# ScalarE's two blocks of one-hots in layer 0 go one place later, behind one more stage copy

## The chip, the cores and the metric

The kernel runs on one core of a Trainium2 chip. The metric is the device time of one execution in microseconds (us), the median over the runs shown.

## What is computed

Two graph layers over 12,500 nodes with 64 features and 212,500 edges, sorted by target (`dst`). Cut to what matters:

```python
# layer 0
agg = segment_sum(x[src], dst, 12500)
x = layernorm(x + relu((x + agg) @ W1 + b1) @ W2 + b2)
# layer 1
messages = gelu(concat([x[src], edge_attr]) @ W_msg + b_msg)
agg = segment_sum(messages, dst, 12500)
x = layernorm(x + gelu(((1 + eps) * x + agg) @ W_upd + b_upd))
```

The change is in layer 0, in the part that fetches `x[src]` for half of the edges.

## The kernel before

Edges come in tiles of 128 and groups of 8 tiles: 208 groups a layer. A **half step** (`half_step0(j)`, once on each engine, j from 0 to 103) handles two groups. From group 16 on (j = 8), every even group is a gathered one: GpSimd fetches its rows of x by eight indirect DMAs (line 650). Every odd group is a **picked** one: its rows are assembled by TensorE, with m = j - 8.

How a picked group is made. SyncE loads a block `slots` of node rows that earlier work has put in order in DRAM; GpSimd gathers two tiles of list rows (line 665). For each half of the group (four tiles, number hh = 2m or 2m + 1):

- TensorE spreads the edges' codes over all partitions (`spread_codes`, line 1524), into one PSUM bank, `code_ps`.
- VectorE compares them with the partition number: the one-hot of rank 0 (`rank_onehots`, line 1128).
- ScalarE makes the two other one-hots (`list_onehot`, lines 732, 734, 740, 741): |code - number| twice out of the bank, then relu(1 - that) twice. It waits for VectorE's first.
- TensorE multiplies the one-hots with `slots` and `list_rows` in two parts (`pick_rows`, lines 1546 and 1550), summing into `pick_ps`. The half 2m is picked early in the half step, 2m + 1 late; the one-hots of half 2m + 2 are made in the half step ahead of its use.
- ScalarE copies the finished `pick_ps` to SBUF (`copy_picked`, line 765). TensorE sums it into its targets at the start of the next half step (`sum_rows(g - 1)`, line 1458), and VectorE adds these sums to the accumulator (`add_group`, line 981). Only then may the next sum be made.

Between all this the half step prepares the slots of a later **slab** (8 half steps) by **hops**. A hop is two matmuls (line 1503) into one of two PSUM banks; ScalarE copies it to `stage` as bf16 (`stage_hops`, line 758), SyncE stores it. Hop n + 2 may start only when the copy of hop n is done. Every second hop needs a new block of slot one-hots, from `spread_row_no` on TensorE (line 1485) and `slot_onehot` on VectorE (line 1114). A slab has 50 hops, dealt out as 7, 6, 7, 6, 7, 6, 7 and 4 to its half steps, and within one to eight **turns**, 0 to 7, the same on all engines:

```python
turns_of = TURNS - 3 if slab_ends(j) else TURNS
return all_of[len(all_of) * turn // turns_of:len(all_of) * (turn + 1) // turns_of]
```

Seven hops give one in each of the turns 1 to 7 (even j), six leave turns 0 and 4 without one (odd j). 88 half steps from j = 8 on have both hops and picked groups; the last eight have no hops.

Also in the half steps: a **node turn** of one pair of node blocks. For even j `up` on TensorE, `hidden0` (the relu, line 769) on ScalarE, `out0` (line 1598) on TensorE, `center` on VectorE, `root` on ScalarE. For odd j `scale0` on VectorE, `x1_t` on TensorE (line 1605), `keep_x1` on ScalarE (lines 784 to 788), `message_rows` on TensorE. And the preparation of the lists: `count_ranks` (line 1562), `take_ranks` and `mark_bins` (1046, 1039), for odd j `make_codes` (line 1086, the costly one) and `sum_lists` (lines 1582 and 1586).

The order on each engine is the order in which the code writes it. TensorE's half step (line 1624) reads, with h1 to h7 for the hops of turns 1 to 7, and less the small parts: sum of the picked group before, spread codes 2m + 1, h1, up, pick 2m part 0, h2, pick 2m part 1, h3, (x1_t), sum of the gathered group, spread codes 2m + 2, h4, out0, h5, pick 2m + 1 part 0, h6, (message_rows), pick 2m + 1 part 1, h7, (sum_lists). ScalarE's is `half_step0` at line 790, with copies c1 to c7 of these hops.

Of the kernel before, what the change touches and what calls it, by code (L numbers as in the profile page):

```python
# [40 lines left out]
def gnn_kernel(nc, x, src, dst, edge_attr, w1, b1, w2, b2, w_msg, b_msg, w_upd, b_upd, eps, out):  # L41
# [105 lines left out]
    def hops_at(j, turn):  # L147

        all_of = hops_of(j)
        turns_of = TURNS - 3 if slab_ends(j) else TURNS  # L150
        return all_of[len(all_of) * turn // turns_of:len(all_of) * (turn + 1) // turns_of]
# [24 lines left out]
    with ExitStack() as ctx:  # L176
# [268 lines left out]
        def node_turn(step):  # L445

            return (step - LAG, step * STEP - 3, 1) if step >= LAG else None

        def stores_of(b, n):

            return (n - b + STAGES - 1) // STAGES
# [254 lines left out]
        def _(act):  # L706
# [18 lines left out]
            def list_onehot(n, hh):  # L725

                s, b = L[n], hh % SLOTS
                act.wait_ge(s.rank_pick, hh + 1)
                if hh >= 1:
                    act.wait_ge(s.list_pick, hh)  # L730
                if n == 0:
                    nc.scalar.activation(away_1[:, :], code_ps[0:BINS, :], ACT.Abs, bias=part_col[0:BINS, 1:2], scale=-1.0
                                         ).then_inc(rank_away, 1)
                nc.scalar.activation(away[:, :], code_ps, ACT.Abs, bias=part_1[:, 0:1]).then_inc(s.list_away, 1)  # L734
                act.wait_ge(s.list_away, hh + 1)
                if hh >= SLOTS:
                    act.wait_ge(s.picked, hh - SLOTS + 1)
                if n == 0:
                    act.wait_ge(rank_away, hh + 1)
                    nc.scalar.activation(pick[0:BINS, b, 1, :], away_1[:, :], ACT.Relu, bias=iota_n[0:BINS, 1:2], scale=-1.0)  # L740
                nc.scalar.activation(pick[:, b, RANKS, :], away[:, :], ACT.Relu, bias=iota_n[:, 1:2], scale=-1.0  # L741
                                     ).then_inc(s.list_pick, 1)

            def stage_hops(n, j, turn):

                s = L[n]
                for at in hops_at(j, turn):
                    chunk, part = at // HOPS, at % HOPS
                    b = chunk % STAGES
                    act.wait_ge(s.hop, at + 1)  # L750
                    if part == 0:
                        if chunk >= STAGES:
                            act.wait_ge(s.stored[b], 16 * (chunk // STAGES))
                        elif n == 0:
                            act.wait_ge(x_split_step, 5 * x_chunks)
                        else:
                            act.wait_ge(L[0].stored[b], 16 * stores_of(b, n_slabs * hops))
                    nc.scalar.copy(stage[:, b, part * hop_f:(part + 1) * hop_f], hop_ps[n][at % 2]).then_inc(s.staged, 1)  # L758

            def copy_picked(m):  # L760
                s, e = L[0], m % SLOTS
                act.wait_ge(s.picked, 2 * m + 2)
                if m >= SLOTS:
                    act.wait_ge(s.summed, group_of_e(m - SLOTS) + 1)
                nc.scalar.copy(picked[:, e, :], pick_ps).then_inc(copied, 1)  # L765
# [5 lines left out]
            def hidden0(s, j, n):  # L771
                hidden(s, ACT.Relu, b1_col[:, 0:1], j, n)
# [4 lines left out]
            def root(s, j, n):  # L777
                act.wait_ge(s.step, NORM * j + 5)
                nc.scalar.activation(std[:, 0:2 * n], var[:, 0:2 * n], ACT.Sqrt, bias=ln_eps[:, 0:1], scale=1.0 / d
                                     ).then_inc(s.std_ready, 1)  # L780

            def keep_x1(s, j, n):
                act.wait_ge(s.x1_t, j + 1)
                nc.scalar.copy(x1t[:, 0:n * P], wide_ps[:, 0:n * P])
                act.wait_ge(eps_made, 1)
                nc.scalar.activation(nodes_of(j, n), wide_ps[:, 0:n * P], ACT.Copy, scale=one_eps[:, 0:1]
                                     ).then_inc(s.x1t_ready, 1)
                nc.scalar.copy(nodes[:, bass.ds(j * P, n * P)], x1[:, 0:n * P]).then_inc(s.acc_set, 1)

            def half_step0(j):  # L790
                m = j - lead
                turn = node_turn(j // 2)
                for k in (0, 1):
                    stage_hops(0, j, k)
                if m >= 0:
                    list_onehot(0, 2 * m + 1)
                if turn and j % 2 == 0:
                    hidden0(N[0], turn[0], turn[2])
                for k in (2, 3):
                    stage_hops(0, j, k)  # L800
                if turn and j % 2 == 1:
                    keep_x1(N[0], turn[0], turn[2])
                stage_hops(0, j, 4)
                if 0 <= m + 1 < n_e:
                    list_onehot(0, 2 * m + 2)
                for k in (5, 6):
                    stage_hops(0, j, k)
                if m >= 0:
                    copy_picked(m)
                stage_hops(0, j, 7)  # L810
                if turn and j % 2 == 0:
                    root(N[0], turn[0], turn[2])

            for j in range(halves):
                half_step0(j)
# [1028 lines left out]
```

## Time and profile before

| | |
|---|---|
| median of 3 runs | 2976.49 us (2966.21 to 2978.78) |
| the profiled execution | 2985.03 us, span 2983.2 us |
| busy over the span | TensorE 2291.7 us (77%), VectorE 2070.6 (69%), ScalarE 1724.6 (58%), GpSimd 2110.5 (71%) |
| granted TensorE clock, mean | 0.871 of full speed |
| layer 0, half steps 8 and on | about 210 to 1470 us from the span's start |
| layer 1 | about 1500 us to the end |

The profile is one execution. Busy shares are means over stages; "idle before, released by" at a row says how long its engine stood still before that instruction, and whose work ended that. Where a wait is for two things, the later one is named.

### The profile page before, as it was taken

The page shows a single profiled execution, that of the slowest core. Times are in us where ns is not written, and L with a number is a line of the kernel's source. Part 1 is how long each engine was busy: PE and PEld are TensorE (multiplying, and loading weights), DVE is VectorE, ACT ScalarE, POOL GpSimd, SP SyncE. Part 2 cuts the span into 40 slices and gives each one's busy share as a digit, 9 for nine tenths or more (in the row PEclk, how much of TensorE's full clock was granted, in tenths as well). Part 3 has the DMA queues.
Part 4 walks back from the last instruction along what each step waited for, and adds up shares of the span by engine and source line. Part 5 has one row for each costly group of instructions (what it writes and reads, how often), then busy time and mean ns, then how long its engine had stood idle before and what let it go on. Part 6 is the DMA issues. An engine that isn't in the chain of part 4 may idle for free.

```text
span 2983.2 us, 84499 instructions
## 1 busy us (share of the span) xinstructions
PE 2291.7 (77%) x31810; PEld 2065.0 (69%) x31810; DVE 2070.6 (69%) x4538; ACT 1724.6 (58%) x3309; POOL 2110.5 (71%) x2188
## 2 busy tenths in 40 slices
PE   3457777788877877877525788888888888888887
PEld 3347777777777777766524678777777778787876
DVE  7668888888888888875413566666666666666655
ACT  1026666666666666666412466666666666666665
POOL 6677777777777777777457777766667667666774
PEclk7578888988889888898766899999999999999999
DMA  4235555555555555555333577676677667676773
GB/s 119 99 88 127 127 130 127 130 133 125 131 122 128 138 125 126 129 134 121 71 105 77 144 162 172 155 160 159 157 162 161 156 158 166 152 163 156 162 159 83
DMA packets 714681, 402.72 MB, mean 135 GB/s; under 512 B 573425, under 2 KB 678589, under 8 KB 714030
## 3 DMA queue, kind: packets, MB, share of 16 engines
q1 hardware_dynamic: 644648, 319.56, 41.8%
q0 software_dynamic: 69632, 77.73, 13.8%
q8 instruction: 262, 4.29, 0.6%
q14 instruction: 139, 1.14, 0.1%
HBM read 263.09 MB, written 133.99 MB: 133 GB/s over the span
## 4 chain that ended last, share of the span: by engine, by line
PE 44%; DVE 23%; ACT 13%; issue 10%; DMA 4%; POOL 4%; DVEq 1%; SPq 0%; ACTq 0%; POOLq 0%
PE psum L1458 21%; PE psum L1723 6%; DVE pick L1131 5%; ACT away L734 4%; ACT stage L758 4%; POOL rows L650 4%; DVE pick L1128 3%; PE psum L1503 3%; PE psum L1546 3%; DMA shared<-in_edge_attr 3%; DVE in_list L1086 3%; DVE onehot L967 2%; PE psum L1524 2%; DVE slot_pick L1114 2%; PE psum L1485 2%
## 5 line engine op out<-in xcount | busy, mean ns | idle before, releaser
L650 POOL DMA_INDIRECT rows<-in_x,src_idx x896 | 894.6, 998 | 299.0 <-issue 266.2
L650 POOL DMA_INDIRECT rows<-msg_table,src_idx x896 | 848.4, 947 | 321.6 <-issue 272.2
L758 ACT CAST stage<-psum 128x384 bf16<-128x384 f32 x1200 | 536.7, 477 | 601.0 <-PE psum L1503 589.0
L1503 PE MATMUL psum<-table,slot_pick 125*128 125x192 bf16 x2400 | 410.7, 254 | 292.3 <-ACT stage L758 206.7
L1458 PE MATMUL psum<-onehot,shared 128*64 128x96 f32 x4852 | 593.0, 289 | 45.2 <-ACT shared L765 39.5
L1458 PEld LDWEIGHTS psum<-onehot,shared 128*64 128x64 f32 x4852 | 528.6, 167 | 92.2 <-ACT shared L765 50.0
L1114 DVE TENSOR_SCALAR slot_pick<-psum,part_col 125x512 bf16<-125x512 f32 x600 | 446.5, 744 | 98.3 <-PE psum L1485 96.1
L981 DVE TENSOR_TENSOR acc<-acc,psum 64x48 f32 x832 | 165.3, 199 | 465.0 <-PE psum L1458 452.2
L1546 PE MATMUL psum<-slots,pick 100*128 100x64 bf16 x9216 | 475.6, 194 | 3.6 <-issue 1.4
L734 ACT ACTIVATE away<-psum,part 128x512 f32<-128x512 f32 x384 | 262.8, 684 | 292.8 <-DVE pick L1131 292.7
L1546 PEld LDWEIGHTS psum<-slots,pick 100*128 100x128 bf16 x9216 | 423.4, 99 | 9.8 <-issue 2.6
L1503 PEld LDWEIGHTS psum<-table,slot_pick 125*128 125x128 bf16 x2400 | 180.5, 101 | 348.4 <-DVE slot_pick L1114 162.0
L967 DVE TENSOR_TENSOR onehot<-psum,dst_loc 128x768 f32<-128x768 f32 x416 | 394.5, 948 | 3.0 <-issue 1.0
L1550 PE MATMUL psum<-list_rows,pick 128*128 128x64 bf16 x4608 | 394.0, 194 | 0.0
L1723 PE MATMUL psum<-wedge_diag,shared 128*128 128x128 f32 x1664 | 261.1, 306 | 77.9 <-ACT shared L828 70.7
L1723 PEld LDWEIGHTS psum<-wedge_diag,shared 128*128 128x128 f32 x1664 | 226.4, 211 | 95.0 <-ACT shared L828 87.1
L665 POOL DMA_INDIRECT list_rows<-msg_parts,list_idx x192 | 181.5, 945 | 140.6 <-PE psum L1550 95.2
L741 ACT ACTIVATE pick<-away,iota_n 128x512 bf16<-128x512 f32 x384 | 274.2, 714 | 6.3
L1485 PE MATMUL psum<-slot_row,ident_b 100*128 100x128 bf16 x2400 | 243.0, 225 | 7.6 <-DVE slot_row L1106 7.6
L1550 PEld LDWEIGHTS psum<-list_rows,pick 128*128 128x128 bf16 x4608 | 247.5, 99 | 0.0
L665 POOL DMA_INDIRECT list_rows<-x_parts,list_idx x192 | 183.4, 955 | 80.9 <-issue 52.8
L1131 DVE TENSOR_TENSOR pick<-psum,part_col 100x1024 bf16<-100x1024 f32 x192 | 235.2, 1225 | 6.3 <-issue 0.3
(148 smaller groups left out, 3348.2 us busy)
## 6 DMA issues: line engine op xcount, KB each, us to landing
slot_rows<-stage SPq DMA_DIRECT2D x600, 192.0 KB
slots<-slot_rows SPq DMA_DIRECT2D x192, 600.0 KB
shared<-in_edge_attr SPq DMA_DIRECT2D x207, 256.0 KB
rows<-in_x,src_idx POOLq DMA_INDIRECT x896
rows<-msg_table,src_idx POOLq DMA_INDIRECT x896
x_parts<-table SPq DMA_DIRECT2D x1, 4687.5 KB
table<-msg_parts SPq DMA_DIRECT2D x1, 4687.5 KB
msg_parts<-shared SPq DMA_DIRECT2D x47, 96.0 KB
```

The lines of the kernel that those rows point to most:

```text
L650: pool.indirect_dma_start(out=rows[:, h, k * d:(k + 1) * d], out_offset=None, in_=from_table, in_offset=bass.IndirectOffsetOnAxis(ap=src_i ...
L665: pool.indirect_dma_start(out=list_rows[:, e, k, :], out_offset=None, in_=from_parts, in_offset=bass.IndirectOffsetOnAxis(ap=list_idx[:, 2 ...
L734: nc.scalar.activation(away[:, :], code_ps, ACT.Abs, bias=part_1[:, 0:1]).then_inc(s.list_away, 1)
L758: nc.scalar.copy(stage[:, b, part * hop_f:(part + 1) * hop_f], hop_ps[n][at % 2]).then_inc(s.staged, 1)
L967: nc.vector.tensor_tensor(onehot[:, h, :, :], iota_ps.rearrange("p (a n) -> p a n", a=1).to_broadcast([P, GROUP, WINDOW]), dst_loc[:, g * ...
L1114: nc.vector.tensor_scalar(slot_pick[:, b, :], row_no_ps[0:ROWS, :], part_col[0:ROWS, 0:1], None, ALU.is_equal).then_inc(s.slot_pick, 1)
L1131: nc.vector.tensor_tensor(pick[0:BINS, b, 0:RANKS, :], code_ps[0:BINS, :].rearrange("p (a e) -> p a e", a=1).to_broadcast([BINS, RANKS, LI ...
L1458: last = nc.tensor.matmul(sums_ps, of_tile(k), onehot[:, g % SLOTS, k, :], start=k == 0, stop=k == k_last)
L1503: last = nc.tensor.matmul(hop_ps[n][at % 2][:, i * d3:(i + 1) * d3], slot_pick[:, chunk % SLOTS, c * SLOT:(c + 1) * SLOT], table[:, chunk ...
L1546: nc.tensor.matmul(to, pick[0:BINS, b, r, edges], slots[:, e, t * RANKS + r, k * d:(k + 1) * d], start=fresh and i == r == k == 0, stop=Fa ...
L1550: last = nc.tensor.matmul(to, pick[:, b, RANKS, edges], list_rows[:, m % ROWS_AHEAD, hh % 2, k * d:(k + 1) * d], start=False, stop=k == PA ...
L1723: last = nc.tensor.matmul(to[:, k * P:(k + 1) * P], eat[:, h, k * P:(k + 1) * P], wedge_diag[:, :], start=alone_in_bank or k == 0, stop=al ...
```

## The change

On ScalarE, in layer 0 alone, `list_onehot(0, 2m + 1)` stood behind the copies of turns 0 and 1 and now stands behind those of 0 to 2; `list_onehot(0, 2m + 2)` stood behind turn 4's and now stands behind turn 5's. `hidden0` keeps its place behind the first of these blocks, and `keep_x1` its place ahead of turn 4. Nothing is added or removed, and no other engine's order is touched.

```diff
             def half_step0(j):
                 m = j - lead
                 turn = node_turn(j // 2)
-                for k in (0, 1):
+                for k in (0, 1, 2):
                     stage_hops(0, j, k)
                 if m >= 0:
                     list_onehot(0, 2 * m + 1)
                 if turn and j % 2 == 0:
                     hidden0(N[0], turn[0], turn[2])
-                for k in (2, 3):
-                    stage_hops(0, j, k)
+                stage_hops(0, j, 3)
                 if turn and j % 2 == 1:
                     keep_x1(N[0], turn[0], turn[2])
-                stage_hops(0, j, 4)
+                for k in (4, 5):
+                    stage_hops(0, j, k)
                 if 0 <= m + 1 < n_e:
                     list_onehot(0, 2 * m + 2)
-                for k in (5, 6):
-                    stage_hops(0, j, k)
+                stage_hops(0, j, 6)
                 if m >= 0:
                     copy_picked(m)
                 stage_hops(0, j, 7)
```

ScalarE, first part of an even half step with seven hops (L758 is a stage copy, the four lines 732 to 741 one block of one-hots, L769 `hidden0`; `l0_slot_rows_picked` is the signal of a hop). Before:

```order
L758 CAST stage<-psum 128x384 [waits l0_slot_rows_picked]
L732 ACTIVATE shared<-psum,part_col 100x512 [waits l0_list_onehots_made,l0_rank_onehots_made]
L734 ACTIVATE away<-psum,part_1 128x512
L740 ACTIVATE pick<-shared,iota_n 100x512 [waits rank_1_distances_made,l0_halves_picked,l0_list_distances_made]
L741 ACTIVATE pick<-away,iota_n 128x512
L769 ACTIVATE hid<-psum,b1_col 128x128 [waits n0_up_done]
L758 CAST stage<-psum 128x384 [waits l0_slot_rows_stored1,l0_slot_rows_picked]
```

and now:

```order
L758 CAST stage<-psum 128x384 [waits l0_slot_rows_picked]
L758 CAST stage<-psum 128x384 [waits l0_slot_rows_stored1,l0_slot_rows_picked]
L732 ACTIVATE shared<-psum,part_col 100x512 [waits l0_list_onehots_made,l0_rank_onehots_made]
L734 ACTIVATE away<-psum,part_1 128x512
L740 ACTIVATE pick<-shared,iota_n 100x512 [waits rank_1_distances_made,l0_halves_picked,l0_list_distances_made]
L741 ACTIVATE pick<-away,iota_n 128x512
L769 ACTIVATE hid<-psum,b1_col 128x128 [waits n0_up_done]
```

The copy c2, with its wait for hop h2, moved ahead of the block; the block and `hidden0` behind it follow it.

ScalarE, second part of the same half step, from c4 to L765, which is `copy_picked`. Before:

```order
L758 CAST stage<-psum 128x384 [waits l0_slot_rows_stored2,l0_slot_rows_picked]
L732 ACTIVATE shared<-psum,part_col 100x512 [waits l0_list_onehots_made,l0_rank_onehots_made]
L734 ACTIVATE away<-psum,part_1 128x512
L740 ACTIVATE pick<-shared,iota_n 100x512 [waits rank_1_distances_made,l0_halves_picked,l0_list_distances_made]
L741 ACTIVATE pick<-away,iota_n 128x512
L758 CAST stage<-psum 128x384 [waits l0_slot_rows_picked]
L758 CAST stage<-psum 128x384 [waits l0_slot_rows_stored3,l0_slot_rows_picked]
L765 COPY shared<-psum 128x512 [waits l0_group_summed,l0_halves_picked]
```

and now:

```order
L758 CAST stage<-psum 128x384 [waits l0_slot_rows_stored2,l0_slot_rows_picked]
L758 CAST stage<-psum 128x384 [waits l0_slot_rows_picked]
L732 ACTIVATE shared<-psum,part_col 100x512 [waits l0_list_onehots_made,l0_rank_onehots_made]
L734 ACTIVATE away<-psum,part_1 128x512
L740 ACTIVATE pick<-shared,iota_n 100x512 [waits rank_1_distances_made,l0_halves_picked,l0_list_distances_made]
L741 ACTIVATE pick<-away,iota_n 128x512
L758 CAST stage<-psum 128x384 [waits l0_slot_rows_stored3,l0_slot_rows_picked]
L765 COPY shared<-psum 128x512 [waits l0_group_summed,l0_halves_picked]
```

The copy c5 moved ahead of the block, c6 and `copy_picked` still stand behind it.

## Rows read from the trace of the kernel before

**Rows 1.** Stretch 300 to 1300: busy us (instructions) of PE, PEld, DVE, ACT, POOL.
```profile
300.00:1300.00 1000.00, 799.59 (x12118) 722.63 (x12116) 876.13 (x2237) 661.21 (x1343) 744.93 (x764) 0.89 0.52 128
```

**Rows 2.** Who waited for whom, 300 to 1300 us: us in total, times, longest.
```profile
PE psum L1503 <- ACT stage L758: 75.2, 52, 2.1
...
POOL list_rows L665 <- PE psum L1550: 28.1, 20, 2.9
...
PE psum L1458 <- ACT shared L765: 14.2, 38, 0.5
```

**Rows 3.** ScalarE in an even half step: start, us, what [idle before, released by].
```profile
841.22 0.48 ACT L758 CAST stage<-psum 128x384 bf16<-128x384 f32 x1 [5.13 <-PE psum L1503]
841.69 0.69 ACT L732 ACTIVATE shared<-psum,part_col 100x512 f32<-100x512 f32 x1
842.27 0.68 ACT L734 ACTIVATE away<-psum,part 128x512 f32<-128x512 f32 x1
...
844.23 0.35 ACT L769 ACTIVATE hid<-psum,b_col 128x128 f32<-128x128 f32 x1
844.48 0.84 ACT L758 CAST stage<-psum 128x384 bf16<-128x384 f32 x2
846.02 0.48 ACT L758 CAST stage<-psum 128x384 bf16<-128x384 f32 x1 [0.69 <-PE psum L1503]
846.86 0.69 ACT L732 ACTIVATE shared<-psum,part_col 100x512 f32<-100x512 f32 x1 [0.36 <-DVE pick L1128]
...
849.39 0.84 ACT L758 CAST stage<-psum 128x384 bf16<-128x384 f32 x2
850.12 0.60 ACT L765 COPY shared<-psum 128x512 f32<-128x512 f32 x1
```

**Rows 4.** TensorE in the same half step: h2, codes, out0, h5, h6, h7, the sum.
```profile
842.75 0.35 PE L1503 MATMUL psum<-table,slot_pick 125*128 125x192 bf16 x2
...
845.42 0.40 PE L1524 MATMUL psum<-ident_b,codes 128*128 128x128 bf16 x4
...
846.22 0.38 PE L1598 MATMUL psum<-w_diag,hid 128*128 128x128 f32 x2
846.44 0.33 PE L1503 MATMUL psum<-table,slot_pick 125*128 125x192 bf16 x2
...
847.54 0.34 PE L1503 MATMUL psum<-table,slot_pick 125*128 125x192 bf16 x2 [0.24 <-DVE slot_pick L1114]
...
849.91 0.34 PE L1503 MATMUL psum<-table,slot_pick 125*128 125x192 bf16 x2 [1.06 <-ACT stage L758]
850.77 1.53 PE L1458 MATMUL psum<-onehot,shared 128*64 128x96 f32 x16 [0.53 <-ACT shared L765]
```

**Rows 5.** VectorE around the end of that half step.
```profile
846.07 0.75 DVE L1128 TENSOR_SCALAR pick<-psum,part_col 100x512 bf16<-100x512 f32 x1
...
851.86 0.56 DVE L1039 TENSOR_TENSOR in_bin<-iota_n,row_bin 128x400 bf16<-128x400 f32 x1
852.45 0.41 DVE L981 TENSOR_TENSOR acc<-acc,psum 64x48 f32 x2
```

**Rows 6.** Odd half step whose last hop waits for ScalarE: ScalarE, VectorE, TensorE.
```profile
805.56 0.69 ACT L732 ACTIVATE shared<-psum,part_col 100x512 f32<-100x512 f32 x1 [1.16 <-DVE pick L1128]
...
805.90 2.58 DVE L1086 TENSOR_TENSOR in_list<-iota_n,list_at 128x512 bf16<-128x512 f32 x4
...
808.62 0.50 PE L1503 MATMUL psum<-table,slot_pick 125*128 125x192 bf16 x2 [2.09 <-ACT stage L758]
808.91 0.61 PE L1582 MATMUL psum<-row_bin,in_list 128*128 128x2 bf16 x16
```

**Rows 7.** TensorE, last hop of another odd half step, behind VectorE.
```profile
835.23 0.34 PE L1503 MATMUL psum<-table,slot_pick 125*128 125x192 bf16 x2 [2.81 <-DVE slot_pick L1114]
```

**Rows 8.** TensorE, the picked group's sum behind two even half steps.
```profile
797.50 1.53 PE L1458 MATMUL psum<-onehot,shared 128*64 128x96 f32 x16 [0.53 <-ACT shared L765]
...
876.65 2.61 PE L1458 MATMUL psum<-onehot,shared 128*64 128x96 f32 x16 [0.22 <-ACT shared L765]
```

## The prediction

> **What bounds the kernel now.** I read the busy times of the stretch of layer 0 that the change touches first. VectorE is busy 876 us of 1000, TensorE 800, ScalarE 661 [rows 1]. GpSimd's indirect DMAs leave it little room, yet it waits 28.1 us for TensorE's picks [rows 2], so it runs ahead and does not set the pace. No engine is full, so the time hangs on who waits for whom at the seams.
>
> The list of waits says more [rows 2]. TensorE's largest is for a stage copy, 75.2 us in 52 waits: a hop that may not start because ScalarE's copy of the hop two before it stands behind a block of one-hots. That is what the change goes for. But in the same list there are 38 waits of TensorE for `copy_picked` [rows 2], and 38 is the number of even half steps in these 1000 us (from the sum at 797.50 to that at 850.77 are four half steps [rows 4, 8], 13.3 us each). So in every even half step a second wait on ScalarE stands right behind the first.
>
> The timeline of one even half step shows both. h7 starts at 849.91 after 1.06 us of waiting for c5, and the picked group's sum at 850.77, after 0.53 us of waiting for `copy_picked` [rows 4]. On ScalarE the second block of one-hots starts at 846.86, when VectorE's is done, then c5 and c6 from 849.39 and `copy_picked` at 850.12, done 850.72 [rows 3]. The sum feeds VectorE's add at 852.45; VectorE had finished its own work at 851.86 + 0.56 = 852.42 [rows 5]. So at this seam two chains end together: VectorE's own work, and ScalarE's one-hots, copies, TensorE's sum. What makes ScalarE's chain shorter gains nothing there; what makes it longer costs nearly all of it. This tie is what the forecast rests on.
>
> **The change, part by part, in the even half step.** The durations are those of rows 3 and 4, and an engine starts some 0.03 us after its releaser (850.72 to 850.77 and less).
>
> 1. *c2 ahead of the first block.* The block now waits for h2, which stands on TensorE behind a part of the picks and ends at 842.75 + 0.35 = 843.10. c2 starts 843.13 and the block 0.47 later (c1 to block: 841.22 to 841.69), at 843.60 and not 841.69. It takes 2.54 us (to 844.23) and ends at 846.14, where it ended at 844.23: 1.91 us later.
> 2. *Who waits for this block.* The codes of half 2m + 2 overwrite the bank that its first two operations read: those end at 843.60 + 0.58 + 0.68 = 844.86, TensorE gets there at 845.42. Free, with half a microsecond left. The pick that uses the block comes after h5. Free. Behind the block stand `hidden0` and c3, and they are not free. The relu is done at 846.14 + 0.35 = 846.49; out0 was at 846.22 and goes to 846.52. c3 starts 0.25 behind the relu's start, at 846.39, done 846.87; h5 needs it, and goes from 846.44 to 846.90 [rows 3, 4].
> 3. *c5 ahead of the second block.* h5 ends at 847.23, its copy runs 847.26 to 847.73, and the block starts at 847.73 instead of 846.86. VectorE's one-hot has been ready since 846.07 + 0.75 = 846.82 [rows 5]; the block now waits for a hop instead. It ends 2.53 us later, at 850.26, one stage copy (0.36) and not two (0.73) follows, then `copy_picked` (0.60): done 851.22, against 850.72.
> 4. *The stall of h7.* c5 is done at 847.73, h7 never waits again. But behind it stands the sum, which now waits until 851.25: **0.48 us later than before**. The 1.06 us are not gained, they join the wait for `copy_picked`. VectorE's add moves from 852.45 to 852.93, less the few hundredths for which VectorE was itself the later: 0.45 us.
>
> In this seam nothing absorbs it afterwards: VectorE goes from the add into its next one-hot without a gap. The other even half steps have the same orders; I take 0.45 for each of 44, **+20 us**, with 0.3 as the lower end (where TensorE reaches h2 early, the first block was held by VectorE anyway) and 0.55 as the upper.
>
> *Odd half steps.* Three of four do not change: the last hop waits up to 2.81 us for slot one-hots that VectorE makes only behind its `in_list` work [rows 7], or there is no such hop, and TensorE's list sums wait for `in_list` itself; ScalarE's 0.4 us more or less lie beside that. In the fourth kind the last hop waits 2.09 us for c5, with list sums right behind it [rows 6]. Here h5 comes early and c5 fits into ScalarE's wait for VectorE (1.16 us [rows 6]). The hop is then free at once, and the list sums start when `in_list` ends, 805.90 + 2.58 = 808.48, plus 0.03, and not 808.91: 0.4 us gained, once a slab, 11 times: **-4 us**.
>
> *The clock.* TensorE's sum takes 1.53 us at 2.4 GHz and 2.61 at 1.2 [rows 8]: after an idle stretch of some two microseconds the clock is granted at either level. Half steps like rows 4's, with 1.06 + 0.53 us of idle, had 1.53 in all 21 in the trace, two of which are shown. The other even kind, where the two waits make about two microseconds, had the slow value in 8 of 22, such as the one at 876.65. Once the waits join to two microseconds everywhere, the first kind may go the way of the second: 8 more slow sums at 1.08 us are +9 us, none is 0. I take half, **+4 us**, and keep 0 and 21 x 1.08 = 23 for the range. The Trainium skill (TensorE: Matmul & The Clock Gate, section on a second failure mode) says that short idle gaps between groups of matmuls let the clock swing between its levels. By that rule this term would be the full +9 and the time 3002; the rows say only that it can go either way.
>
> *Elsewhere.* The very first block, in half step 7, goes behind one more copy, once: under 3 us. SyncE's stores wait for stage copies that move by under 2 us, and no wait of TensorE for slots shows in this stretch. GpSimd gets slack. Layer 1 is not touched.
>
> Sum: 20 - 4 + 4 = +20 us. Against the profiled execution that is 2985 + 20 = 3005; it lies 8.5 us above the median, so for the median **2997 us**. About 0.5% (15 us) is what a measurement of this kernel can tell from no change.
>
> **Rivals.**
> - *c5 fits into the gap in the even half steps too.* Then the block starts as before, one stage copy has left the way to `copy_picked`, and each even seam gains 0.36 us (0.73 - 0.36), the fourth odd kind its 0.4: 44 x 0.36 + 4 = 20 us, **2956**. It decides at one point: c3 must be done before h5 is due, 846.44, and h5 copied by 846.82. With the first block ending at 846.14 and relu and c3 behind it I get 846.87, so half a microsecond speaks against it, and VectorE's tie caps the gain. A page goes further: the Trainium skill (Perfetto Trace Analysis, Optimization Strategy) says to find the gaps of the engine that matters and make what it waits for start sooner. By it the 75.2 us per 1000 [rows 2] are the prize: 88 us over the 88 half steps of 13.3 us, so 2889. The row of `copy_picked` waits speaks against that. Together 0.10.
> - *No measurable change.* The seam costs 0.3 us, or VectorE had a little slack, the clock stays: 13 - 6 = +7 us, **2984**. For it: the smaller kinds of rows; against: the tie in rows 5. 0.30.
> - *The clock falls everywhere.* 36 of 44 sums, all but the 8 that are slow already, at 1.08 more: +39 on the 16, **3032**. Against: the second kind shows only 8 of 22. 0.08, within the slower cases.
>
> **How the numbers follow.** The forecast has 0.52, the clock case 0.08, so slower by over 0.5% is 0.60; no measurable change 0.30; faster 0.10. The range leaves out the faster case and the top of the clock case: from 2976, the lower end of the seam cost less the scatter of the runs, to 3022, with 23 us of clock on the seam's 20.
>
> **What would show each step.** In the profile after: TensorE's waits for stage copies nearly gone from the hops; its waits for `copy_picked` about 2 us each in the even half steps instead of 0.2 to 0.5; the second block of one-hots released by TensorE's hop, not by VectorE; even half steps longer by 0.4 to 0.5 us, the fourth odd kind shorter by 0.4. It is wrong if `copy_picked` ends at the old distance from the previous sum or earlier, or if VectorE shows idle time in front of its add without the half steps growing.

## The result, and the profile after

The change takes 2985.2 us against 2974.65 us, medians of 20 runs each: ratio 1.0031, 95% interval 1.0017 to 1.0045. A second set of runs of the same code (below) gave 1.0036 (1.0016 to 1.0056). So the kernel is slower by about 11 us. The forecast was 2997, slower by over 0.5%; the time lies inside the range of 2976 to 3022 and the sign is right, but the effect is about half of what was forecast, and falls under the bound of 0.5%.

The profiled execution took 2998.06 us (span 2996.2, granted clock 0.867), the longest of its 20. It stands 13 us above the profiled execution of before, where the medians differ by 11.

The same stretch of the kernel after, busy us of each engine as in [rows 1]:

```profile
300.00:1300.00 1000.00, 805.84 (x11952) 721.80 (x11949) 866.16 (x2205) 647.84 (x1324) 735.16 (x754) 0.87 0.50 126
```

Every engine did a little less of its fixed work in these 1000 us, VectorE 866 where it had 876. TensorE is busier (806 for 800) with fewer instructions (11,952 for 12,118), because more of its work ran at 1.2 GHz: the granted clock is 0.87 of full speed where it was 0.89. Who waited for whom in that stretch (us in total, times, longest):

```profile
ACT stage L758 <- PE psum L1502: 336.0, 174, 6.3
...
PE psum L1457 <- ACT shared L765: 72.9, 37, 2.1
...
DVE acc L980 <- PE psum L1457: 69.3, 122, 1.6
...
PE psum L1502 <- DVE slot_pick L1113: 54.1, 22, 3.0
POOL list_rows L665 <- PE psum L1549: 41.8, 24, 3.5
```

(Lines behind 806 are one lower than before, the code is one line shorter.) TensorE's largest wait of before, a hop for a stage copy with 75.2 us in 52 waits [rows 2], is gone from the list. In its place stands the wait of the sum for `copy_picked`: 72.9 us in 37 waits, where it was 14.2 in 38. Of the 75.2, 56.3 stood in even half steps, 70.5 together with the 14.2; in their place stand the 72.9. The other 18.8 stood in odd half steps, where TensorE now waits for `in_list` instead.

The half step that answers to the one of [rows 3, 4], ScalarE:

```profile
847.70 0.48 ACT L758 CAST stage<-psum 128x384 bf16<-128x384 f32 x1 [3.92 <-PE psum L1502]
849.31 0.48 ACT L758 CAST stage<-psum 128x384 bf16<-128x384 f32 x1 [1.13 <-PE psum L1502]
849.69 0.69 ACT L732 ACTIVATE shared<-psum,part_col 100x512 f32<-100x512 f32 x1
...
852.23 0.35 ACT L769 ACTIVATE hid<-psum,b_col 128x128 f32<-128x128 f32 x1
852.48 1.38 ACT L758 CAST stage<-psum 128x384 bf16<-128x384 f32 x3
853.75 0.69 ACT L732 ACTIVATE shared<-psum,part_col 100x512 f32<-100x512 f32 x1
...
856.30 0.45 ACT L758 CAST stage<-psum 128x384 bf16<-128x384 f32 x1
856.66 0.58 ACT L765 COPY shared<-psum 128x512 f32<-128x512 f32 x1
```

c2 waits for h2, and the block follows 0.38 us behind it. c3, c4 and c5 run in one group, and the second block starts behind c5, with no wait for VectorE ahead of it. TensorE:

```profile
848.94 0.33 PE L1502 MATMUL psum<-table,slot_pick 125*128 125x192 bf16 x2
...
850.13 1.53 PE L1457 MATMUL psum<-onehot,rows 128*64 128x96 f32 x16
...
852.63 0.49 PE L1597 MATMUL psum<-w_diag,hid 128*128 128x128 f32 x2
853.00 0.34 PE L1502 MATMUL psum<-table,slot_pick 125*128 125x192 bf16 x2
...
857.29 1.53 PE L1457 MATMUL psum<-onehot,shared 128*64 128x96 f32 x16 [2.11 <-ACT shared L765]
```

and VectorE's add of that sum (against the last row of [rows 5], which had no wait):

```profile
858.97 0.41 DVE L980 TENSOR_TENSOR acc<-acc,psum 64x48 f32 x2 [0.37 <-PE psum L1457]
```

The picked sum waits 2.11 us for `copy_picked`, and VectorE 0.37 us for the sum. From the start of the gathered sum (850.13) to the start of the picked one it is 7.16 us. I call this distance the **even seam**. Before it was 6.82 here (the gathered sum of that half step started at 843.95) and in nearly all even half steps. What lies between a picked sum's start and the next gathered sum's I call the **head**.

Taken from TensorE's timeline for some 80 half steps, the means of the two profiled executions, in us, are:

| | before | after | second set of the change |
|---|---|---|---|
| even seam (4 of 8) | 6.83 | 7.12 | 7.09 |
| seam of the fourth odd kind (1 of 8) | 7.99 | 7.17 | 7.22 |
| seam of the other odd ones (3 of 8) | 8.51 | 8.65 | 8.66 |
| head behind an even half step (4 of 8) | 5.06 | 5.29 | 5.33 |
| head behind an odd half step (4 of 8) | 6.18 | 6.16 | 6.08 |
| eight half steps | 105.82 | 107.38 | 107.23 |
| picked sums behind an even half step over 1.6 us, of 40 | 7 | 19 | 21 |
| picked sums behind an odd half step over 1.6 us, of 40 | 40 | 38 | 36 |

A picked sum takes 1.53 us at 2.4 GHz; over 1.6 us, some or all of it ran at 1.2 GHz, and I call it slow. (Some expectations below give 17, 35, 16 and 18 of 40; the traces have 19, 40, 18 and 20.)

Over the 80 half steps from the first picked sum on, that is 1056.5 us before and 1072.5 after (+16); all the rest of the program differs by -3. By the medians the whole is +11, so about 2 us of the 13 belong to these two executions and not to the change.

One split of the +16 needs no model. In all 40 even seams, before and after, the granted clock is 0.99 or more (1.00 in the two above, 843.95 to 850.77 and 850.13 to 857.29). Their +0.29 us each is therefore the order of the work alone. The growth in the heads is another matter: it goes with the slow sums.

### The profile page after: what moved, and what is told of

Read it like the earlier page. It is cut to its first block, busy times and chain, and to the rows that moved or that the text cites. A ratio compares the mean times of both kernels' runs of the same rounds, so it can differ in the third digit from the quotient of the medians.

```text
span 2996.2 us, 84499 instructions
## 1 busy us (share of the span) xinstructions
PE 2308.0 (77%) x31810; PEld 2072.7 (69%) x31810; DVE 2071.4 (69%) x4538; ACT 1719.6 (57%) x3309; POOL 2109.6 (70%) x2188
## 4 chain that ended last, share of the span: by engine, by line
PE 47%; DVE 18%; ACT 15%; issue 11%; POOL 4%; DMA 3%; SPq 1%; DVEq 1%; ACTq 0%; POOLq 0%
PE psum L1457 21%; PE psum L1722 6%; DVE pick L1130 5%; ACT away L734 4%; PE psum L1502 4%; POOL rows L650 4%; ACT stage L758 3%; DVE in_list L1085 3%; PE psum L1545 3%; PE psum L1523 3%; ACT pick L741 2%; ACT shared L732 2%; DVE pick L1127 2%; PE psum L1484 2%; DMA shared<-in_edge_attr 2%
## 5 line engine op out<-in xcount | busy, mean ns | idle before, releaser
L758 ACT CAST stage<-psum 128x384 bf16<-128x384 f32 x1200 | 548.9, 477 | 681.3 <-PE psum L1502 675.5
L1545 PE MATMUL psum<-slots,pick 100*128 100x64 bf16 x9216 | 482.6, 196 | 2.8 <-issue 2.1
L1545 PEld LDWEIGHTS psum<-slots,pick 100*128 100x128 bf16 x9216 | 429.7, 100 | 9.6 <-issue 3.3
```

Of the source, the lines that this page charges most:

```text
L1545: nc.tensor.matmul(to, pick[0:BINS, b, r, edges], slots[:, e, t * RANKS + r, k * d:(k + 1) * d], start=fresh and i == r == k == 0, stop=Fa ...
```

## The experiments

Every kernel below was timed beside the kernel before on the same chip. Ratios are to it, with 95% intervals; about 0.2% can be told apart.

### Which of the two moves costs

Theory: the first move (c2 ahead of the block) delays relu, c3 and h5; the second (c5 ahead) then makes the block wait for h5. The rival: each costs by itself. First the first move alone, against before:

```diff
-                for k in (0, 1):
+                for k in (0, 1, 2):
                     stage_hops(0, j, k)
...
-                for k in (2, 3):
-                    stage_hops(0, j, k)
+                stage_hops(0, j, 3)
```

> Only the first block of one-hots moves (behind c2); the second stays behind c4. Theory 1 (ScalarE's chain from h2 to copy_picked is what got longer, as the trace of the change shows it: an even half step has 7.1 to 7.2 us from the gathered sum to the picked sum instead of 6.8): this move alone pushes hidden0, c3 and c4 late and with them the second block by about 0.2 us, so 7.0 us in the even half steps and some +8 us (44 x 0.2) in all; no odd half step gains, the hop's wait of 2.09 us stays. Theory 2 (the loss comes from the second move, which puts a hop's copy ahead of a block that VectorE had released): no change, within 3 us. Theory 3 (the loss is TensorE's clock, because the two waits join): the waits do not join here, no change.

Measured: 1.0037 (1.0015 to 1.0060). The even seam is 6.97, the hops' waits for stage copies stay at 66.5 us in 46 waits. The seam is what theory 1 said and the time a little more (+12 us), but only 44 x 0.14 = 6 us of it are even seams. The three other odd seams grew from 8.51 to 8.84, 11 us over 33 of them, though the order was expected to cost nothing there. That part goes with the clock: one such seam took 8.27 us at a granted clock of 1.00 before (353.11 to 361.38) and 9.34 at 0.85 in this run (350.17 to 359.51), with 2.81 and 2.86 us of waits on TensorE. The slow picked sums behind even half steps stayed at 7 of 40, so that count does not show all of the low clock. Then the second move alone:

```diff
-                stage_hops(0, j, 4)
+                for k in (4, 5):
+                    stage_hops(0, j, k)
                 if 0 <= m + 1 < n_e:
                     list_onehot(0, 2 * m + 2)
-                for k in (5, 6):
-                    stage_hops(0, j, k)
+                stage_hops(0, j, 6)
```

> Only the second block moves (behind c5); the first stays behind c1. Theory 1: h5 is not late, c5 costs the block 0.3 us and takes 0.37 off behind it, so the even half steps keep 6.8 us between the sums; the fourth odd kind gets shorter from 8.0 to about 7.2 us, as in the trace of the change, 11 times: -9 us, faster by 0.3%. Theory 2 (this move is the loss): +10 us or more. Theory 3 (clock): the two waits join to about two microseconds as in the full change, more picked sums at 2.6 us, +5 to +10 us on top of what else happens.

Measured: 0.9956 (0.9936 to 0.9976), 2960.07 us, **faster by 13 us** by the ratio. The two do not add up: +0.37% and -0.44% would be -0.07%, and together they are +0.31 to +0.36%. ScalarE's timeline of this kernel shows why:

```profile
836.29 0.48 ACT L758 CAST stage<-psum 128x384 bf16<-128x384 f32 x1 [0.82 <-PE psum L1503]
837.08 0.48 ACT L758 CAST stage<-psum 128x384 bf16<-128x384 f32 x1 [0.30 <-PE psum L1503]
837.45 0.69 ACT L732 ACTIVATE shared<-psum,part_col 100x512 f32<-100x512 f32 x1
...
840.35 0.59 ACT L765 COPY shared<-psum 128x512 f32<-128x512 f32 x1
```

The block starts 0.37 us behind c5's start, and `copy_picked` 2.90 us behind the block, where it was 850.12 - 846.86 = 3.26 [rows 3]. In the place where ScalarE waited for VectorE's one-hot it now copies c5. That is the mechanism of the prediction's first rival, and it holds for the second move as long as c3 is early. Its gain of 0.36 us in each even seam does not: TensorE waits 1.70 us ahead of the sum, where it was 1.06 + 0.53 in two pieces [rows 4]:

```profile
834.23 1.53 PE L1458 MATMUL psum<-onehot,rows 128*64 128x96 f32 x16
...
840.99 1.53 PE L1458 MATMUL psum<-onehot,shared 128*64 128x96 f32 x16 [1.70 <-ACT shared L765]
```

The seam here is 6.76; its mean over all even half steps is 6.75, for 6.83. Per eight half steps the gain of about 1.25 us is 4 x 0.08 in the even seams, 0.92 in the fourth odd kind (7.07), 4 x 0.14 in the odd heads, less 3 x 0.13 in the other odd seams and 4 x 0.04 in the even heads.

The unchanged change once more, in another set, to know how well the small ratio holds:

> The change as it is, again, beside the double dose and the combination. Even half steps 7.0 to 7.2 us between the sums, the fourth odd kind 7.0 to 7.4, +0.1 to +0.5%. In its trace the slow picked sums may fall on other half steps than in the first trace (17 of 40 behind even ones there).

Measured: 1.0036 (1.0016 to 1.0056), 2989.12 us; seams as in the table above.

### By which way the first move costs

If the loss ran through relu and out0, the relu ahead of the first block would give it back. Against the change:

```diff
-                if m >= 0:
-                    list_onehot(0, 2 * m + 1)
                 if turn and j % 2 == 0:
                     hidden0(N[0], turn[0], turn[2])
+                if m >= 0:
+                    list_onehot(0, 2 * m + 1)
```

> The full change, and hidden0 goes ahead of the first block of one-hots, so that out0 no longer waits. If the loss runs by way of h5, which waits for c3 behind the block: c3 stands where it stood, 7.1 to 7.2 us between the sums in the even half steps and +0.3% as in the change, within 4 us of it. If it runs by way of the late relu and out0: 13 us less than the change, at the kernel before or under it.

Measured: 1.0027 (1.0004 to 1.0050), even seam 7.09, slow picked sums 19 of 40: the change's own values within what can be told, though this ratio alone would not exclude a gain of 2 or 3 us. The relu's place is free; the way left is block, c3, h5. If so, a second dose must cost more than the first, since the slack behind the block is used up. Against the change, the first block also behind c3:

```diff
-                for k in (0, 1, 2):
+                for k in (0, 1, 2, 3):
                     stage_hops(0, j, k)
...
-                stage_hops(0, j, 3)
```

> The change, and the first block goes one more place back, behind c3 as well. If the loss grows with the lateness of this block: it starts 0.6 to 0.9 us later than in the change, the relu and out0 behind it now hold h5, and the even half steps take 7.7 to 7.9 us between the sums: +0.6 us x 44 = +25 us against the change, +1.0 to +1.3% against the kernel before. If the block's place does not matter (VectorE's own work or the clock sets these half steps): within 5 us of the change.

Measured: 1.0179 (1.0153 to 1.0206), 3027.94 us, more than the 1.0 to 1.3% expected. Even seams are 7.87, as expected; what was not expected is that the heads behind them grew too (5.65 for 5.29), with 32 of 40 sums slow. Who waited for whom, 300 to 1300 us:

```profile
DVE acc L979 <- PE psum L1456: 103.4, 121, 2.4
...
PE psum L1456 <- ACT shared L765: 73.6, 36, 2.2
...
PE psum L1596 <- ACT hid L769: 25.7, 36, 0.9
...
PE psum L1544 <- ACT pick L741: 10.9, 24, 0.8
```

The wait for `copy_picked` is as long as in the change (72.9), yet the seams are 0.75 us longer: out0 waits for the relu in 36 half steps, picks wait for ScalarE's one-hots, and VectorE's wait for the sums grew from 69.3 to 103.4. In this dose the pick and the relu cost as well, so it shows that a later block costs more, but not that block, c3 and h5 are the only way. TensorE's row of out0:

```profile
898.21 0.49 PE L1596 MATMUL psum<-w_diag,hid 128*128 128x128 f32 x2 [0.85 <-ACT hid L769]
```

### How firm VectorE's tie at the seam is

The prediction said that what makes ScalarE's chain shorter gains nothing. `copy_picked` one place earlier, ahead of c6, shortens it by one stage copy, with the change and without it. Against the change:

```diff
-                stage_hops(0, j, 6)
                 if m >= 0:
                     copy_picked(m)
-                stage_hops(0, j, 7)
+                for k in (6, 7):
+                    stage_hops(0, j, k)
```

> The full change, and copy_picked goes ahead of c6. Theory 1: ScalarE's chain is 0.37 us shorter than in the change, the even half steps return to 6.8 us, and the odd kind keeps its gain: 13 us better than the change, so about 3 us under the kernel before (-0.1%). Theory 3 (clock): TensorE still idles some 1.7 us in one piece ahead of the sum, so most of the loss stays: +5 us or more against the kernel before.

Measured: 0.9977 (0.9956 to 0.9997), 2968.76 us: the change's loss is undone, even seam 6.79 for 7.12, slow picked sums behind even half steps 0 of 40. TensorE still stands still for 1.4 to 1.7 us ahead of these sums, for 1.8 to 2.1 in the change; so the 13 us expected from the seams came together with a gain of the clock in the heads (4.83 for 5.29). And against before:

```diff
-                for k in (5, 6):
-                    stage_hops(0, j, k)
+                stage_hops(0, j, 5)
                 if m >= 0:
                     copy_picked(m)
-                stage_hops(0, j, 7)
+                for k in (6, 7):
+                    stage_hops(0, j, k)
```

> The kernel before, and copy_picked goes ahead of c6, 0.37 us earlier. If the tie at the seam holds (VectorE finishes its own work 0.03 us before the add that waits for the sum), nothing is gained in the even half steps: within 3 us of the kernel before, the add still 1.7 us or more behind the sum's start because VectorE is not ready. If ScalarE's chain alone sets the seam: 44 x 0.36 = -16 us (-0.5%).

Measured: 0.9982 (0.9961 to 1.0003), no difference that can be told, though the even seam fell by 0.34 (6.49). In the kind of half step of [rows 4] the head grew from 5.17 to 5.43 us and gave back most of it. So the tie takes most of the gain there; it is not complete. Both good edits together, second move and early `copy_picked`, on before:

> The second move alone, and copy_picked ahead of c6. The second move alone measured -0.44%, with 6.5 to 6.8 us between the sums. If VectorE's own work bounds the seam from there on: within 4 us of the second move alone, and the half microsecond taken from between the sums comes back behind the picked one. If ScalarE's chain still bounds it: 44 x 0.36 = 16 us less, -1.0%.

Measured: 0.9926 (0.9897 to 0.9954), 2954.07 us, even seam 6.36, the shortest of all.

### What the clock has to do with it

Slow picked sums behind even half steps rose from 7 to 19 of 40. To take the idle time away without shortening anything, h6 is done nine times over in the even half steps of the change: the repeated matmuls compute the same values into the same bank (extra work, same result). They fill the time in which TensorE waited anyway:

```diff
-                for i in range(hop_bins):
+                for i in list(range(hop_bins)) * times:
...
-                do_hops(0, j, 6)
+                do_hops(0, j, 6, 1 if m < 0 else 9 if j % 2 == 0 else 1)
```

> The full change, and in even half steps TensorE does hop h6 nine times over instead of once (16 more matmuls with the same result, about 1.3 us in a place where it idles some 2 us before the picked sum; the pick behind it still ends ahead of ScalarE's copy). If the clock is a part of the loss (in the trace of the change 17 of 40 picked sums behind even half steps take over 1.6 us, 7 of 40 before): the slow sums become rare, the time falls by 8 to 15 us against the change, to between -0.2% and +0.1% of the kernel before. If the clock plays no part: it stays at the change's +0.3%, or is worse where the filler delays the pick.

Measured: 1.0063 (1.0043 to 1.0082), 2993.87 us.

```profile
882.77 1.65 PE L1502 MATMUL psum<-table,slot_pick 125*128 125x192 bf16 x18
...
886.13 1.53 PE L1457 MATMUL psum<-onehot,shared 128*64 128x96 f32 x16 [0.62 <-ACT shared L765]
```

The wait ahead of the sum is 0.62 us and no picked sum behind an even half step is slow (0 of 40). The heads there fell from 5.29 to 4.84. But nothing is gained: the three other odd seams went from 8.65 to 8.95, the fourth odd kind from 7.17 to 7.37, the even seams to 7.20, and eight half steps take 107.34 for 107.38. The low clock went elsewhere. The same on before, with h6 thirteen times in the odd half steps only, where all 40 picked sums behind them are slow:

```diff
-                do_hops(0, j, 6)
+                do_hops(0, j, 6, 1 if m < 0 else 1 if j % 2 == 0 else 13)
```

> The kernel before, and in odd half steps TensorE does h6 thirteen times over (24 more matmuls, about 2 us in the place where it waits 2 to 2.8 us for VectorE or ScalarE ahead of h7). If the fall of the clock there is what makes the following picked sum 2.8 us and the work behind it slow: the sum returns to 1.5 us in most odd half steps with this filler, and the time falls by 15 us or more (33 half steps of 1 to 2 us, less what VectorE's own work then bounds). If that fall is not due to the idle time, or VectorE bounds these half steps anyway: within 5 us of the kernel before.

Measured: 0.9922 (0.9892 to 0.9952), 2951.98 us. In one odd half step:

```profile
820.50 2.31 PE L1503 MATMUL psum<-table,slot_pick 125*128 125x192 bf16 x26
...
824.43 0.34 PE L1503 MATMUL psum<-table,slot_pick 125*128 125x192 bf16 x2 [0.83 <-DVE slot_pick L1114]
...
825.23 0.89 PE L1586 MATMUL psum<-rank_row,in_bin 128*100 128x2 bf16 x16
826.05 1.53 PE L1458 MATMUL psum<-onehot,shared 128*64 128x96 f32 x16
```

Slow sums behind odd half steps fell from 40 to 20, those behind even ones rose from 7 to 18. The mean granted clock of the execution rose from 0.871 to 0.884. Then the three good edits in one (second move, early `copy_picked`, odd filler):

> The second move alone, copy_picked ahead of c6, and h6 thirteen times over in odd half steps. Measured one by one: -0.44% for the move, -0.74% with copy_picked first, -0.78% for the filler. If the filler's gain (TensorE's clock behind the odd half steps) and ScalarE's are independent: -1.3 to -1.5%, about 2935 us. If the lower clock only moves to other half steps and VectorE's work bounds the rest: no better than -0.8%.

Measured: 0.9926 (0.9911 to 0.9940), 2954.1 us: no better than either half of it. The trace names a cause that neither expectation had. From 300 to 1300 us GpSimd is busy 762.0 us, and another 186.2 + 47.2 us are short gaps of 0.3 us ahead of its DMAs in which it waits for no engine ("issue" in the profile): 995 of 1000 (in before it was 744.9 + 180.9 + 41.3 = 967), and TensorE begins to wait for gathered rows:

```profile
PE psum L1458 <- DMA rows<-in_x,src_idx: 4.7, 3, 2.2
```

A half step takes 1024.2 / 80 = 12.80 us here: GpSimd has become the pace (with the odd filler alone the same sum is 993). What was still open was whether the change's loss is there when the clock does not swing. So both kinds of half step were filled, in before and in the change (`9 if j % 2 == 0 else 13` in the line above). On before:

> The kernel before, with h6 nine times over in even and thirteen times in odd half steps. If idle time of TensorE ahead of a picked sum is what lets its clock fall, the slow sums go from both kinds (7 of 40 and 35 of 40 before; 16 and 18 with the odd filler alone) and the time falls below the odd filler's -0.78%. If a low stretch only moves elsewhere, as the even filler showed (0 of 40 behind even, and +0.6%): no better than -0.8%.

Measured: **0.9874 (0.9848 to 0.9899), 2942.93 us**, the fastest of all; it beats both kernels. On the change:

> The change, with the same two fillers; to be read against the kernel before with both. If ScalarE's longer chain alone is the loss: +0.30 us in each of 44 even half steps and -0.4 us in 11 odd ones (the list sums run at the high clock in both), +9 us between the two, +0.3%. If half of the change's +10 us or more is the clock: 4 us or less between the two, where the clock is the same in both.

Measured: 0.9934 (0.9913 to 0.9954), 2959.79 us. In both, no picked sum behind an even half step is slow, and 17 of 40 behind odd ones. The difference of the two is 17 us by the medians, 11.0 us over the 80 half steps by the profiles (1020.1 and 1031.1), but it is not the clean answer hoped for: the even seams are the same (6.92 and 6.89), and in the change TensorE has waits for gathered rows, which of the other kernels only the combination showed:

```profile
PE psum L1457 <- DMA rows<-in_x,src_idx: 10.6, 6, 3.8
```

These six waits stand in the heads and make up nearly all of the 11.0 us between the two profiles. In before's version GpSimd hardly waits for anything but its own issue:

```profile
POOL rows L650 <- issue: 189.3, 621, 0.3
...
POOL list_rows L665 <- issue: 46.6, 153, 0.3
...
POOL list_rows L665 <- PE psum L1550: 1.5, 5, 0.3
```

With its 759.1 us of busy time (the row in the last section) that is 995 of 1000 us again. At 1020.1 / 80 = 12.75 us a half step GpSimd's ten indirect DMAs have become the pace. What the change costs at a steady clock was not settled.

## Why the prediction was half right

**The tie of two waits on ScalarE** was right, and it is the reason why the stall that went gave nothing: the 1.06 us that h7 gained joined the sum's wait (0.53 [rows 4], 2.11 after; 14.2 us of waits, 72.9 after). That the kernel got slower, and not just no faster, is steps 1 to 3, the late h5: without the first move it is faster by 0.44%. The rule that the first rival took from the Trainium skill (Perfetto Trace Analysis, Optimization Strategy) would have paid 88 us for those waits; the trace does not agree: they went and the kernel was 11 us slower.

Against the start of the gathered sum, the half step of [rows 3, 4] compares like this (each number is a difference of two rows shown; the forecast is what steps 1 to 4 gave):

| later by | forecast | measured |
|---|---|---|
| out0 (2.27 to 2.50) | 0.30 | 0.23 |
| h5 (2.49 to 2.87) | 0.46 | 0.38 |
| second block (2.91 to 3.62) | 0.87 | 0.71 |
| end of `copy_picked` (6.77 to 7.11) | 0.50 | 0.34 |
| VectorE's add (8.50 to 8.84) | 0.45 | 0.34 |

**Step 1**, c2 ahead of the block: right as a chain, wrong by a tenth of a microsecond, and **this is the step that failed**. I took 0.47 us from a stage copy's start to the block's [rows 3]; it is 0.38, here as in the second place (c5, due at 853.37 behind h5, to 853.75). The 0.47 held a wait that its row did not show. VectorE's one-hot for that block was in work until 840.90 + 0.75 = 841.65:

```profile
840.90 0.75 DVE L1128 TENSOR_SCALAR pick<-psum,part_col 100x512 bf16<-100x512 f32 x1
```

and the block started at 841.69. A gap that short carries no bracket, and I read a wait as the engine's own pace. The 0.47 went in twice, in step 1 and again in **step 3**: 0.18 us too much, which covers the difference of 0.16 at the second block (0.87 to 0.71) and at `copy_picked` (0.50 to 0.34). **Step 2** was right but for the same tenth, and the codes' bank was free.

**Step 4**, the joined stall, "0.45 for each of 44": the mean over the even seams is +0.29, so 44 x 0.29 = **+13 us** and not 20. Half of them are like the one above and show mostly +0.35, the rest +0.15 to 0.2. The other half, like the row at 876.65 of [rows 8], show +0.42 mostly, +0.2 in some, and -0.3 in two of 19: there c5 got into the gap, the rival's case. My lower end of 0.3 was the mean. So of the 7 us that this term was too large, 44 x (0.45 - 0.34) = 5 come from the 0.47, and the rest from taking one half step for all 44.

**The fourth odd kind**: -4 forecast, 11 x (7.17 - 7.99) = **-9 us** measured. The hop did come free and the list sums start when `in_list` ends, as said. Before:

```profile
809.38 1.52 PE L1586 MATMUL psum<-rank_row,in_bin 128*100 128x2 bf16 x16
```

and after, in the half step that answers to it:

```profile
814.46 0.33 PE L1502 MATMUL psum<-table,slot_pick 125*128 125x192 bf16 x2
...
816.60 0.55 PE L1581 MATMUL psum<-row_bin,in_list 128*128 128x2 bf16 x16 [1.81 <-DVE in_list L1085]
817.01 0.89 PE L1585 MATMUL psum<-rank_row,in_bin 128*100 128x2 bf16 x16
817.83 2.80 PE L1457 MATMUL psum<-onehot,shared 128*64 128x96 f32 x16
```

The second list sum takes 0.89 us for 1.52: the granted clock is 0.50 during the first of these rows and 1.00 during the second. Of the 0.82 us that the seam lost in the mean, the earlier start is the forecast's 0.4; the other 0.4 is a gain of the clock that I had not looked for, since I had the clock only as a loss. (The picked sum behind it is slow, as it was before.)

**The clock**: +4 forecast, out of 0 to 23. In the profiled execution slow sums rose by 12 of 40, and the even heads by 0.23 us, which is 44 x 0.23 = +10 us; and the other odd seams lie 0.14 higher, 33 x 0.14 = +5. (Before, the second even kind had 9 slow sums of 22, not 8, and a sum that runs wholly at 1.2 GHz takes 2.82 us, not 2.61.) The rule of the Trainium skill (TensorE: Matmul & The Clock Gate, on a second failure mode), short idle gaps between groups of matmuls let the clock swing, gave +9; the rows of this execution agree with it. But by the medians the whole change is +11, and 13 - 9 = 4 are seams, so some +7 are left for clock and everything else. In the forecast's own terms, 20 - 4 + 4 = 20 became 13 - 9 + 7 = 11.

The clock is also what goes with the time from one execution to the next. Of the 20 executions of the change the six with a mean granted clock of 0.867 or 0.868 took 2987 to 2998 us, the four with 0.873 to 0.875 took 2973 to 2980. In the second set, on one chip, the mean over the executions is 0.8738 before and 0.8699 after. Within each kernel of that set a thousandth of clock goes with 0.9 (before) to 2.1 us (the change), so by an estimate from these numbers 4 to 8 of the 11 us go with the clock, which agrees with the +7. It is a correlation: which of clock and time moved first, it does not say.

**What stays open** is how much of the +7 the clock causes. The filler of the even half steps took every slow sum away from there and the kernel was no faster; with both kinds filled, GpSimd's pace covers the question. The prediction had dismissed GpSimd as running ahead, because it waits for picks (28.1 us); with its own issue counted, it was occupied for 967 of 1000 us already. That the low clock goes to another place when one is filled is shown; why, is not.

**The rivals.** "No measurable change", 2984, was the nearest number, with the mechanism of the forecast and the seam at its lower end, which is what the seam did; but its 6 in 13 - 6 was nowhere worked out (the odd half steps gave 4), and the clock did not stay, so that it lies 1 us from the median is partly luck. Twenty runs of each kernel also told the change from none. The top of the range does not come out of its terms either: 2976.5 + 20 + 23 is 3020, not 3022. "c5 fits into the gap", 2956, did not come. The second move by itself does it: the point from which it decides, c3 done before h5 is due, was named rightly, and the first move is what misses it. That its time of 2960.07 lies near 2956 is luck, since the even seams gave 44 x 0.08 = 4 us and not 16, and the fourth odd kind 11 x 0.92 = 10 and not 4. Slower by over 0.5% had been given 0.60 on a sum of +20 whose bound lay at +15; a bound as near as that did not bear so much.

## What to carry to other kernels

A wait that an engine gives up can be worth nothing if the next instruction but one waits for the same source: count the waits for each producer in the list, and see whether the second stands once in every step, before taking the first for a gain. When an edit moves two pieces, try each alone; here one was worth -0.44%, the other cost +0.37%, and together they lost, since the first took the slack that the second needs. Count an engine's own issue time as work before you call it idle. And work a seam out for each kind of step that the schedule deals out, not for one of them times their number.

## What the runs showed of the hardware

Needless matmuls made this kernel faster. Repeating one hop in TensorE's idle time, 9 or 13 times, with no other edit, raised the mean granted clock of the profiled execution from 0.871 to 0.905 of full speed and gave 1.26% (0.9874). In the stretch from 300 to 1300 us of that kernel, against [rows 1]:

```profile
300.00:1300.00 1000.00, 869.44 (x13842) 797.16 (x13842) 898.07 (x2284) 682.86 (x1390) 759.13 (x791) 0.96 0.55 133
```

The granted clock there is 0.96 for 0.89, and VectorE got 898 us of its work done in 1000 us where it had 876. But a filler in one kind of half step alone only partly pays (odd: 0.9922) or not at all (even, on the change: 1.0063 where the change alone has 1.0031 to 1.0036): the stretches at 1.2 GHz turn up in the half steps left unfilled, 7 to 18 of 40 behind even half steps in the first case, odd seams 8.65 to 8.95 in the second.
